# Last layer split by batch: the first batch's normalisation and scans moved ahead of the second batch's expert rows

### What does this kernel compute?

```python
xn = layernorm(x)
s  = attention(xn)                       # layer 2 mixer
h  = xn + causal_attention(rms(xn))      # layer 2 ffn: attention, then
g  = silu(h + top2_of_8_experts(rms(h))) #   8 experts, 2 for each token
x  = x + s * g

xn = layernorm(x)
u  = xn * rsqrt(mean(xn * xn) + 1e-5) * norm_w
f  = mamba2(u[..., :64])                 # a scan over the tokens of a batch
b  = flip(mamba2(flip(u[..., 64:])))     # the same, backwards
s  = xn + concat(f, b) @ op_w.T + op_b   # layer 3 mixer
g  = silu(top2_of_16_experts(xn) + shared_expert(xn))
x  = x + s * g
```

### What does the change do?

The fetch and combination of batch 1's rows, and both batches' gate activation of layer 2, move into the program of layer 3. While the engines meet, ScalarE gates batch 0 and VectorE closes and normalises batch 0 alone. In layer 3 the preparation is split by batch. Batch 0's preparation is followed at once by its two scans (they begin at rounds 4 and 6). Beside them a second stream combines batch 1's rows (8 rounds), normalises them (4) and prepares them together with the first 8 steps of the experts. The scans of batch 1 begin at rounds 22 and 24, and the experts' remaining steps begin at round 17 at a rate of 0.65 instead of 0.5. Some small rooms that must outlive layer 2 get a fixed place.

```diff
-def ended(k, line, layer, last=()):
+def ended(k, line, layer, last=(), between=nothing):
...
         line.wait_ge(*result)
     if line is not k.pool:
         line.e.drain().then_inc(done, 2 if line is k.dve else 1)
+    between()
     line.wait_ge(done, 4 * (layer + 1))
...
+def dve_layernorm_of(k, layer, room, n):
+    dve, m = k.dve, k.norm[layer]
+    st, mv, rs, var, tmp = room["st"], room["mv"], room["rs"], room["var"], room["tmp"]
+    tiles, blocks = slice(n * TPB, (n + 1) * TPB), (2 * n, 2 * n + 1)
+    steps = []
+    def stats_of_closed(i):
+        dve.wait_ge(*m.dve.at("closed", i))
+        for t in range(i * TB, (i + 1) * TB):
+            steps.append(dve.step(dve.e.bn_stats(st[:, t, :], k.x[:, t, :])))
+    dve_close(k, layer - 1, blocks, stats_of_closed)
+    yield 1
+    dve.after(steps[-1])
+    for t in range(n * TPB, (n + 1) * TPB):
+        last = dve.step(dve.e.bn_aggr(mv[:, t, :], st[:, t, :]))
+    dve.after(last)
+    dve.then(dve.e.tensor_scalar(var[:, tiles], mv[:, tiles, 1], LN_EPS, None, ALU.add))
+    rsqrt(k, rs[:, tiles], var[:, tiles], tmp[:, tiles])
+    yield 1
+    for i in blocks:
+        for t in range(i * TB, (i + 1) * TB):
+            ins = dve.e.tensor_scalar(k.xn[:, t, :], k.x[:, t, :], mv[:, t, 0:1], rs[:, t:t + 1], ALU.subtract, ALU.mult)
+        ins.then_inc(*m.dve.up("xn", i))
+        yield 1
+def pe_layernorm_of(k, layer, n):
+    pe, m = k.pe, k.norm[layer]
+    yield 1
+    yield 1
+    for i in (2 * n, 2 * n + 1):
+        bank = k.banks.take(pe, ("ln", layer, i), m.act, "xnT", i)
+        pe.wait_ge(*m.dve.at("xn", i))
+        for q in range(TB):
+            ins = turn(k, bank[:, QUARTERS[q]], k.xn[:, i * TB + q, :])
+        ins.then_inc(*m.pe.up("turned", i))
+        yield 1
+def act_layernorm_of(k, layer, n, gated):
+    act, m = k.act, k.norm[layer]
+    gated(n)
+    yield 1
+    yield 1
+    for i in (2 * n, 2 * n + 1):
+        act.wait_ge(*m.pe.at("turned", i))
+        act.e.activation(k.xnT[:, i * BLK:(i + 1) * BLK], k.banks.see(("ln", layer, i)), ACT.Copy).then_inc(*m.act.up("xnT", i))
+        yield 1
+def through(gen):
+    for _ in gen:
+        pass
...
+def late_room(k):
+    return k.arena.f32(4 * TPB)
+def moe2_plan(k, att, late):
     m = sorted_plan(k, "moe", 2, 8, 512, 1, TPB)
     a = k.arena
...
-def moe2_order(k, m, done, prelude, units, combine, gated):
+def moe2_order(k, m, done, prelude, units, combine, at_end):
     first, second = (units(k, m, n) for n in range(2))
...
+def act_gated2(k, m, n):
+    act, tiles = k.act, m.groups[n]
+    for t in tiles:
+        act.wait_ge(*m.dve.at("combined", t))
+    for i in range(0, len(tiles), TB):
+        g = k.g[:, tiles[i]:tiles[i] + TB, :]
+        act.e.activation(g, g, ACT.Silu).then_inc(*m.act.up("gated", tiles[i] // TB))
...
-    ended(k, k.act, 2)
+    ended(k, k.act, 2, between=lambda: act_gated2(k, L.f, 0))
...
-    ended(k, k.dve, 2, [L.f.pool.at("gate_bias")])
+    m, n = L.f, len(L.f.groups) - 1
+    last = range(unit(m, n, m.units[n] - 3), unit(m, n, m.units[n]))
+    stored = [(m.stored[u % 3], k.value((m.name, "stored", u))) for u in last]
+    ended(k, k.dve, 2, [m.pool.at("gate_bias"), *stored], lambda: through(dve_layernorm_of(k, 3, L.norm, 0)))
...
+def dve_prepare3(k, m, R, norm, n):
+    dve, tiles = k.dve, slice(n * TPB, (n + 1) * TPB)
+    dve_row_squares(k, norm, tiles)
+    if n == 0:
+        for v in R.xT:
+            for b in range(NBATCH):
+                at = 2 + b * PAIRED
+                dve.e.memset(v[:, at - 2:at + 1], 0.0)
+                ins = dve.e.memset(v[:, at + TPB * P - 1:at + TPB * P + 2], 0.0)
+        ins.then_inc(*m.dve.up("zeros"))
+    dve.then(dve.e.tensor_scalar(R.sq[:, tiles], norm["sq"][:, tiles], 1e-5, None, ALU.add))
+    rsqrt(k, R.rs[:, tiles], R.sq[:, tiles], R.tmp[:, tiles])
+    yield 1
+    for i in (2 * n, 2 * n + 1):
...
+PREPARE_STEPS = 4
+SECOND_BATCH = 22
+def layer3_order(first, late, ffn, prepared, mamba):
+    begin = lambda n: 2 * n + (SECOND_BATCH - 4 if n >= 2 else PREPARE_STEPS if n else 0)
+    streams = [(behind(g, begin(n)), 1) for n, g in enumerate(mamba)]
+    streams[0] = (in_turn(first, mamba[0]), 1)
+    interleave((in_turn(late, together(prepared, first_steps(ffn, 8))), 1), *streams, (behind(ffn, 17), 0.65))
 def pe_layer3(k, L):
     weights_ready(k, k.pe, 3)
     k.pe.wait_ge(*k.norm[3].dve.at("halved"))
-    pe_layernorm(k, 3)
-    ffn = pe_ffn3(k, L.f, L.room)
-    interleave((pe_prepare3(k, L.p, L.R), 1), (first_steps(ffn, 8), 1))
-    interleave(*[(behind(pe_mamba(k, m), 2 * n), 1) for n, m in enumerate(L.d)], (ffn, 0.5))
+    through(pe_layernorm_of(k, 3, 0))
+    late = in_turn(some(TPB), pe_layernorm_of(k, 3, 1))
+    layer3_order(pe_prepare3(k, L.p, L.R, 0), late, pe_ffn3(k, L.f, L.room), pe_prepare3(k, L.p, L.R, 1),
+                 [pe_mamba(k, m) for m in L.d])
     ended(k, k.pe, 3)
 def act_layer3(k, L):
     weights_ready(k, k.act, 3)
     k.act.wait_ge(*k.norm[3].dve.at("halved"))
-    act_layernorm(k, 3)
-    ffn = act_ffn3(k, L.f, L.room)
-    interleave((act_prepare3(k, L.p, L.R), 1), (first_steps(ffn, 8), 1))
-    interleave(*[(behind(act_mamba(k, m), 2 * n), 1) for n, m in enumerate(L.d)], (ffn, 0.5))
+    through(act_layernorm_of(k, 3, 0, nothing))
+    late = in_turn(some(TPB), act_layernorm_of(k, 3, 1, lambda n: act_gated2(k, k.late2.f, n)))
+    layer3_order(act_prepare3(k, L.p, L.R, 0), late, act_ffn3(k, L.f, L.room), act_prepare3(k, L.p, L.R, 1),
+                 [act_mamba(k, m) for m in L.d])
     ended(k, k.act, 3)
 def dve_layer3(k, L):
     weights_ready(k, k.dve, 3)
-    dve_layernorm(k, 3, L.norm)
-    dve_row_squares(k, L.norm)
-    ffn = dve_ffn3(k, L.f, L.room)
-    interleave((dve_prepare3(k, L.p, L.R, L.norm), 1), (first_steps(ffn, 8), 1))
-    interleave(*[(behind(dve_direction3(k, m, L.d[n - 1]), 2 * n), 1) for n, m in enumerate(L.d)], (ffn, 0.5))
+    late = in_turn(dve_sorted_combine(k, k.late2.f, 1), dve_layernorm_of(k, 3, L.norm, 1))
+    layer3_order(dve_prepare3(k, L.p, L.R, L.norm, 0), late, dve_ffn3(k, L.f, L.room),
+                 dve_prepare3(k, L.p, L.R, L.norm, 1), [dve_direction3(k, m, L.d[n - 1]) for n, m in enumerate(L.d)])
     ended(k, k.dve, 3, [m.pool.at("yz", TPB - 1) for m in L.d])
 def pool_layer3(k, L):
     weights_ready(k, k.pool, 3)
-    interleave(*[(behind(pool_mamba(k, m), 2 * n), 1) for n, m in enumerate(L.d)])
+    begin = lambda n: 2 * n + (SECOND_BATCH - 4 if n >= 2 else PREPARE_STEPS)
+    interleave(*[(behind(pool_mamba(k, m), begin(n)), 1) for n, m in enumerate(L.d)])
     ended(k, k.pool, 3)
```

More of the change, by code:

```diff
@@ L467, in dve_layernorm, with dve_row_squares @@
             ins.then_inc(*m.dve.up("xn", t // TB))
-def dve_row_squares(k, room):
+def dve_row_squares(k, room, tiles=slice(0, NT)):
     dve = k.dve
-    dve.then(dve.e.tensor_tensor(room["sq"], room["rs"], room["rs"], ALU.mult))
-    dve.then(dve.e.tensor_tensor(room["sq"], room["sq"], room["mv"][:, :, 1], ALU.mult))
+    sq, rs = room["sq"][:, tiles], room["rs"][:, tiles]
+    dve.then(dve.e.tensor_tensor(sq, rs, rs, ALU.mult))
+    dve.then(dve.e.tensor_tensor(sq, sq, room["mv"][:, tiles, 1], ALU.mult))
 def pe_layernorm(k, layer):
@@ L2624, in dve_attention_start @@
     rsqrt(k, m.rs, m.sq, m.tmp)
-SCATTER_STEPS, GATHER_STEPS = 5, 4
+SCATTER_STEPS = 5
 HELD, BACK_FROM = 7, 8
-def moe2_plan(k, att):
+def late_room(k):
+    return k.arena.f32(4 * TPB)
+def moe2_plan(k, att, late):
     m = sorted_plan(k, "moe", 2, 8, 512, 1, TPB)
@@ L2638, in moe2_plan @@
     m.bias = a.bf16(2 * 512 + 2 * P)
+    m.g1[1], m.g2[1], m.idx[1] = late[:, 0:TPB], late[:, TPB:2 * TPB], late[:, 2 * TPB:4 * TPB].bitcast(I32)
     m.w1, m.w2, m.w3, m.idx_e = weight(k, "f2_w1"), weight(k, "f2_w2"), weight(k, "f2_w3"), weight(k, "idx8")
@@ L2700, in moe2_order @@
     yield from beside(second, combine(0), BACK_FROM)
[L2701 to L2704, removed]
+    at_end()
     yield 1
@@ L2751, in prelude @@
         yield from act_sorted_places(k, m, n)
[L2753 to L2761, removed]
+    yield from moe2_order(k, m, done, prelude, act_sorted_units, no_combine(m), nothing)
+def act_gated2(k, m, n):
[5 more added lines that the diff above has]
+        act.e.activation(g, g, ACT.Silu).then_inc(*m.act.up("gated", tiles[i] // TB))
 def dve_moe2(k, m, att, done):
@@ L2785, in prelude, with layer3_weights @@
         yield from dve_sorted_places(k, m, n)
[L2787 to L2790, removed]
+    def layer3_weights():
+        weights_ready(k, dve, 3)
+        dve_weights3(k)
     yield from moe2_order(k, m, done, prelude, dve_sorted_units, lambda n: dve_sorted_combine(k, m, n), layer3_weights)
@@ L2797, in plan_layer2 @@
     L = Shared()
-    L.norm = layernorm_room(k)
+    L.norm, late = layernorm_room(k), late_room(k)
+    k.late2 = L
     L.att = attention_plan(k)
     L.lin = mixer2_plan(k, L.att)
-    L.f = moe2_plan(k, L.att)
+    L.f = moe2_plan(k, L.att, late)
     k.gate.append(L.f)
```

(33 more changed lines are left out.)

### What did one profiled run look like?

How to read it: one execution, slowest core, us unless ns; L and a number is a source line. 1 busy time by engine, 2 the same in 40 slices (tenths; PEclk the granted TensorE clock), 3 DMA queues, 4 the chain that set the end, 5 groups by cost and what they waited for, 6 DMA issues and landing times.

```text
span 1809.2 us, 24796 instructions
## 1 busy us (share of the span) xinstructions
PE 1387.6 (77%) x8957; PEld 888.3 (49%) x8974; DVE 993.3 (55%) x2894; ACT 708.0 (39%) x1591; POOL 290.4 (16%) x410
## 2 busy tenths in 40 slices
PE   4899956799694468778877788886899058899895
PEld 3466645588583333433334344533555035566573
DVE  5443365432446867876545546661234455476478
ACT  2255322334221524444642354454344131344342
POOL 0032141520145000000002000000510300032141
PEclk8899976899897678887876889987899557799998
DMA  9000000101001400000010000000110000000000
GB/s 329 27 1 1 1 1 10 61 24 45 15 25 37 175 1 1 1 1 1 1 47 20 24 13 15 13 1 1 57 46 21 25 0 1 1 1 1 1 1 24
DMA packets 44855, 48.46 MB, mean 27 GB/s; under 512 B 3776, under 2 KB 40896, under 8 KB 43456
## 3 DMA queue, kind: packets, MB, share of 16 engines
q1 hardware_dynamic: 38528, 37.42, 6.1%
q0 software_dynamic: 4096, 8.40, 1.6%
q10 hardware_dynamic: 2112, 1.05, 0.2%
HBM read 30.34 MB, written 16.52 MB: 26 GB/s over the span
## 4 chain that ended last, share of the span: by engine, by line
PE 60%; DVE 24%; ACT 8%; issue 4%; POOL 3%; DMA 1%; POOLq 0%; ACTq 0%; DVEq 0%; SPq 0%; another core or an unknown queue 0%
PE banks L338 52%; PE banks L342 6%; DVE weights L2427 4%; ACT arena L2505 2%; DVE arena L2107 2%; PE banks L2350 1%; POOL arena L1662 1%; DVE arena L967 1%; ACT arena L2029 1%; POOL xn L1662 1%; ACT weights L2357 1%; DVE arena L1869 1%; DVE arena L1866 1%; DVE x L417 1%; DVE weights L446 1%
## 5 line engine op out<-in xcount | busy, mean ns | idle before, releaser
L338 PE MATMUL banks<-arena 128*32 128x128 f32 (+7 forms) x3538 | 435.3, 325 | 39.9 <-POOL arena L1414 9.3
L338 PEld LDWEIGHTS banks<-arena 128*128 128x128 f32 (+3 forms) x3538 | 322.0, 182 | 126.3 <-issue 89.3
L338 PE MATMUL banks<-weights 128*128 128x128 f32 (+11 forms) x1527 | 284.8, 340 | 24.9 <-DVE weights L2427 7.7
L338 PEld LDWEIGHTS banks<-weights 128*128 128x128 f32 (+4 forms) x1544 | 155.7, 152 | 147.2 <-issue 98.2
L338 PE MATMUL banks<-arena,weights 128*32 128x512 f32 (+12 forms) x942 | 172.3, 582 | 69.2 <-DVE arena L1375 16.9
L2427 DVE TENSOR_REDUCE weights<-banks 128x1 f32<-128x512 f32 (+5 forms) x344 | 184.1, 596 | 40.1 <-PE banks L338 39.9
L2505 ACT ACTIVATE arena<-banks 128x512 f32<-128x512 f32 x288 | 153.3, 604 | 95.8 <-PE banks L338 94.7
L338 PE MATMUL banks<-xnT,weights 128*128 128x512 f32 (+3 forms) x344 | 176.7, 649 | 2.6 <-DVE weights L2927 2.6
L338 PE MATMUL banks<-weights,arena 128*128 128x128 f32 (+5 forms) x1088 | 167.0, 305 | 14.1 <-ACT arena L909 3.6
L342 PE MATMUL banks<-weights,arena 128*128 128x128 f32 (+1 forms) x672 | 127.4, 302 | 55.0 <-DVE arena L967 23.8
L338 PEld LDWEIGHTS banks<-weights,arena 128*128 128x128 f32 (+3 forms) x1088 | 121.3, 174 | 88.1 <-issue 53.0
(11 more groups left out here) (366 smaller groups left out, 1765.7 us busy)
## 6 DMA issues: line engine op xcount, KB each, us to landing
arena<-w_in SPq DMA_DIRECT2D x2, 2048.0 KB, 9.4
weights<-w_in SPq DMA_DIRECT2D x2, 1838.0 KB, 17.5
sorted<-s SPq DMA_DIRECT2D x2, 1472.0 KB, 21.9
results<-arena SPq DMA_DIRECT2D x46, 64.0 KB, 1.5
sorted<-s SPq DMA_DIRECT2D x1, 2560.0 KB, 26.9
arena<-sorted SPq DMA_DIRECT2D x5, 512.0 KB, 4.3
results<-arena SPq DMA_DIRECT2D x20, 128.0 KB, 1.8
xnT<-sorted SPq DMA_DIRECT2D x10, 256.0 KB, 3.0
```

The source lines that it names most:

```text
L338: return k.pe.e.matmul(out, lhsT, rhs, start=start, stop=stop, skip_group_check=True)
```

### How long did it take before?

| | before |
|---|---|
| time, median of 3 (lowest to highest) | 1805.91 us (1805.19 to 1815.34) |
| the profiled execution, its own time | 1810.51 us |
| its span in the trace | 1809.2 us |
| PE busy | 1387.6 us (77%) |
| DVE busy | 993.3 us (55%) |
| ACT busy | 708.0 us (39%) |
| chain that ended last: PE, DVE, ACT | 60%, 24%, 8% |

### What was predicted before the run?

The prediction took the kernel to be bound, where the change acts, by a serial chain on an idle TensorE. A 57 us head start less 20 us for thinner rounds gave 37, so 1806 - 37 = 1769 us, between 1745 and 1801.

### What happened to the run time?

Faster: a run takes 1.2% less time than it did.

The changed kernel takes 1787.47 us (median of 4 runs, 1779.59 to 1790.08). Its ratio to the kernel before is 0.9878, with a 95% interval from 0.9856 to 0.9901: 1.2% faster. The profiled execution has a span of 1788.7 us, 20.5 less than the 1809.2 of before. TensorE's whole busy time is the same, 1385.1 us against 1387.6.

What follows compares the result with a forecast made beforehand.

Steps and rivals of the forecast that it cites:

- TensorE's work stays the same: Over the whole kernel: the change leaves TensorE's work as it was; no time in us was set on this.
- batch 0's chain: After the last expert unit: gating, closing and normalising batch 0's 8 tiles, already combined at 1401, takes about 10 us.
- layer 3 begins near 1412 us: At layer 3's start: TensorE should begin the layer near 1412, where it waited until 1442.09 before.
- batch 0's scans begin near 1428: In layer 3: batch 0's scans should begin near 1428, some 57 us before 1485.5.
- the scans' head start: In layer 3: batch 0's scans begin near 1428 instead of about 1485.5, a gain of some 57 us.
- thinner rounds at both ends: In the scans' first and last rounds: two scans instead of four, bound by latency, give back 20 us.
- The rival on the other side: In the scan rounds: two scans cost as much as four, 18 more rounds cost 68 us, about 1817 us; no separate chance.

### Why was the prediction right in direction, and about twice too large?

The forecast was 1769 us, 37 us less than before, in a range from 1745 to 1801. The kernel took 1787.47 us: inside the range, 1.2% less than before by the ratio 0.9878 (0.9856 to 0.9901; the runs of before that it uses have a median of 1809.78 us), and 20.5 us less by the profiled executions.

**The main cause of the gain.** TensorE no longer stands idle while batch 1's expert rows come back. Batch 0's rows are combined already, so its 8 tiles are closed and normalised in that time, and layer 3's first transposition comes at 1412.37 us instead of 1442.09, after a wait of 11.06 us instead of 40.28. This is shown by taking it away alone: with the combination of batch 1's rows put back ahead of the layer's beginning, and all other parts of the change kept, the first transposition came at 1434.52 us and the kernel took 1805.70 us, a ratio to before of 1.0002 (0.9979 to 1.0025). The stagger of the scans and the experts' new rate gain nothing without it; the rate was not varied by itself.

**What the forecast had right.** It said that TensorE's work stays the same (1385.1 us busy against 1387.6), that batch 0's chain takes about 10 us, so that layer 3 begins near 1412 us (1412.37), and that batch 0's scans begin near 1428 (1425.68). But it counted the scans' head start from 1485.5 us, where a matmul of the experts stands and not the scans' beginning. On VectorE the first scan's first operation moved from 1498.63 to 1429.26: the head start was 69.4 us and not 57, so this term was 12 us too small.

**The step that failed is the size of what is given back.** The forecast subtracted 20 us for thinner rounds at both ends. Of the 69.4 us about 49 were given back, since 20.5 reached the end. TensorE's work in layer 3 is the same before and after (297.2 and 297.9 us), so the time won is the idle time lost: 29.2 us less in the gap ahead of the layer, 15.4 us more from its first transposition to batch 1's first scan (39.2 instead of 23.8), and 6.8 us less behind that (39.3 instead of 46.1), together 20.6. Two things behind this were shown:

- The early scans are not work in free time. With batch 0's scans held back by about 33 us, to just ahead of batch 1's, and everything else as changed, the way from the first transposition to batch 1's first scan fell from 105.2 to 79.2 us, the rest grew from 271.1 to 298.4, and the kernel took 1791.98 us, only 4.5 more. So these 33 us of the head start are worth between 1 and 9 us: 22.9 us of TensorE work done early made that way 26.0 us longer and left its idle time as it was (39.2 us, and 36.1 without them). Behind, at a granted clock of 0.91 instead of 0.64, the same matmuls took 16.8 us.
- TensorE's waits there are mostly for short chains on VectorE. From batch 0's first scan to batch 1's, 91.9 us, it stood idle for 33.1 us: 12.5 for the scan heads (the chain of VectorE operations with which a scan begins), 9.2 for the routing, 4.5 for the preparation. Each engine works through its rounds in an order that the program fixes, so a chain put into a round delays what stands behind it. With batch 0's scans moved 8 rounds back, behind the combination and normalisation of batch 1, the combination came 14 us sooner after the layer's beginning, and the kernel took 1785.94 us, the same: the wait had moved, not gone. The Trainium skill, page "PSUM — Partial Sum Buffer", section "Engine vs sequencer instructions", says that the queues of ScalarE, VectorE and GpSimd are strictly first in, first out and that matmuls start in program order. The trace fits this: TensorE stands idle for 7.00 us before 1436.22, behind one scan head, and what its program has next follows only then.

The loss is at the front, not at both ends. The last 60 us of the span have 38.5 us of TensorE work in both kernels (38.48 of 59.7 after, 38.50 of 60.0 before), so the tail with two scans costs nothing that this shows.

**The rival on the other side** (a round costs as much with two scans as with four, 18 more rounds cost 68 us, and the kernel takes about 1817 us) was nearly right in its price, though 14 rounds were added and not 18. Before, batch 1's first scan began 4 rounds and 25.7 us after batch 0's, now it begins 18 rounds and 90.3 us after it: 64.6 us more, 4.6 us a round, where the rival had 3.8. The kernel did not come out slower because the head start was 69.4 us and not 57, so that batch 1's scans still begin 4.7 us earlier, and because these rounds hold part of the later work, so that the rest is some 16 us shorter. With four of these rounds taken out, and preparation ahead of routing, the kernel took 1776.30 us; with that order alone 1786.07 us.

**What stays open.** Why four rounds less in front of batch 1's scans bring about 10 us, while the run with batch 0's scans held, where batch 1's began as early, gained nothing, is not shown. Nor is the price of the clock: the granted clock was 0.64 in this stretch, before and after, and matmuls of no use raised it to 0.88, yet the kernel took 1803.41 us, since they need some 45 us of TensorE themselves (an estimate, 24 rounds at 1.88 us).

### What carries over to other kernels?

Work that is ready before a wait ends can go beside the wait, and the most that this can bring is read off the gap: here 40.28 us of idle TensorE became 11.06, and 20.5 of those 29 us reached the end. What is put behind it in the same fixed order is not free merely because the engine shows idle time: ask first what each idle gap waits for, because a gap that waits for a chain on another engine is not filled by giving that engine one more chain. Judge a stagger by the length of the whole stage (367.1 to 376.3 us here), not by how early either batch begins: batch 0's scans began 69 us earlier here, and in the run with them held batch 1's began 30 us earlier still than with the change, for no gain. And check that the row from which a head start is counted is the event itself, on the same engine in both kernels: here the forecast took another one, 13 us ahead of it.

### What did the runs show of the hardware?

Matmuls whose result nobody uses raise TensorE's granted clock too. After 11.06 us of idle time the 8 transpositions ran at a granted clock of 0.50 (the 1.2 GHz level) and took 2.05 us; with that gap filled by 12.04 us of matmuls they ran at 1.00 (2.4 GHz) and took 1.03 us. From 1412.4 us to batch 1's first scan the granted clock then was 0.88 instead of 0.64, and the stretch was 10 us longer: the added matmuls cost more than the higher clock gave back.
